# Softmax numerators split in SBUF and transposed by DMA instead of TensorE, with the weighted sum three tiles behind

**Profiler page.** How to read it: one execution, slowest core, us unless ns; L and a number is a source line. 1 busy time by engine, 2 the same in 40 slices (tenths; PEclk the granted TensorE clock), 3 DMA queues, 4 the chain that set the end, 5 groups by cost and what they waited for, 6 DMA issues and landing times. The chain is left out here.

```text
span 578.6 us, 13375 instructions; the slowest of 8 cores (575.2 to 578.6 us)
## 1 busy us (share of the span) xinstructions
PE 528.3 (91%) x5514; PEld 361.5 (62%) x5514; DVE 456.6 (79%) x737; ACT 379.1 (66%) x698; POOL 137.9 (24%) x182
## 2 busy tenths in 40 slices
PE   0039969899999999999999999999999999999997
PEld 0023534567776677777776677777777777777763
DVE  1498836777788878888888888888888888888872
ACT  2547343588867768777777777777677766666660
POOL 1275263010113424132131231212121311111000
PEclk9999868888888889999999999999999999999999
DMA  7933004001500210300011100130211221212112
GB/s 179 213 117 109 2 0 106 22 20 37 184 19 19 59 35 20 74 2 1 1 30 47 37 2 19 25 70 20 57 42 34 52 78 56 63 50 74 39 37 75
DMA packets 24766, 30.77 MB, mean 53 GB/s; under 512 B 4992, under 2 KB 17280, under 8 KB 24704
## 3 DMA queue, kind: packets, MB, share of 16 engines
q1 hardware_dynamic: 22544, 29.90, 19.6%
q10 hardware_dynamic: 2160, 0.01, 0.3%
HBM read 13.12 MB, written 4.19 MB: 30 GB/s over the span
## 5 line engine op out<-in xcount | busy, mean ns | idle before, releaser
L690 ACT ACTIVATE PT<-TP 128x512 f16<-128x512 f32 x256 | 139.9, 595 | 124.5 <-PE TP L455 124.4
L921 DVE SCALAR_TENSOR_TENSOR PT<-TP,PT 128x512 f16<-128x512 f32 x256 | 164.5, 684 | 44.3 <-ACT PT L690 43.7
L832 DVE TENSOR_REDUCE nmax<-SC 128x1 f32<-128x1024 f32 x128 | 156.4, 1222 | 20.6 <-PE SC L444 16.8
L613 ACT ACTIVATE Pr<-SC,nbias,sscale 128x1024 f32<-128x1024 f32 x128 | 154.5, 1207 | 2.2 <-DVE nbias L833 2.2
L455 PEld LDWEIGHTS TP<-id,Pr 128*128 128x128 f32 x1024 | 124.2, 144 | 28.0 <-issue 4.0
L455 PE MATMUL TP<-id,Pr 128*128 128x128 f32 x1024 | 138.1, 280 | 0.8 <-ACT Pr L613 0.8
L444 PE MATMUL SC<-QK 128*128 128x512 f16 x512 | 137.1, 393 | 1.7 <-DMA QK<-nat 1.7
L474 PE MATMUL AV<-V,PT 128*128 128x64 f16 x3072 | 113.2, 195 | 0.9 <-DVE PT L921 0.9
L474 PEld LDWEIGHTS AV<-V,PT 128*128 128x128 f16 x3072 | 109.8, 99 | 2.7 <-DVE PT L921 1.0
L423 PE MATMUL FB<-XN,Wqkv 128*128 128x512 f16 x360 | 99.4, 407 | 5.2 <-DVE yf L823 4.8
L983 POOL TENSOR_TENSOR nat<-yf,nat 128x512 f16<-128x512 f32 x30 | 34.8, 1160 | 221.3 <-ACT nat L656 221.3
(11 more groups left out here) (100 smaller groups left out, 387.2 us busy)
## 6 DMA issues: line engine op xcount, KB each, us to landing
QK<-nat SPq DMA_DIRECT2D x64, 128.0 KB, 2.4
xc<-in_x_dram SPq DMA_DIRECT2D x8, 512.0 KB, 6.1
QK<-nat SPq DMA_DIRECT2D x64, 64.0 KB, 2.0
xres<-in_x_dram SPq DMA_DIRECT2D x16, 256.0 KB, 3.0
out_dram<-xres SPq DMA_DIRECT2D x16, 256.0 KB, 2.0
QK<-in_L_conv_qkv_w_dram SPq DMA_DIRECT2D x6, 512.0 KB, 18.5
PT<-in_L_conv_proj_w_dram SPq DMA_DIRECT2D x1, 1024.0 KB, 20.9
V<-in_L_conv_gn_w_dram SPq DMA_DIRECT2D x1, 256.0 KB, 10.7
```

The lines of the kernel that those rows point to most:

```text
L613: nc.scalar.activation(Pr[:, i % 2], SC[:, i % 2, :], ACT.Exp, bias=nbias[:, i % 4:i % 4 + 1], scale=sscale[:, 0:1], accum_out=acc[:, (i / ...
L690: nc.scalar.activation(PT[:, i % 2, HI, c], TP[:, c], ACT.Copy, scale=PS) \
L832: chain(v.tensor_reduce(nmax[:, q:q + 1], SC[:, i % 2, :], AX.X, ALU.max, negate=True))
L921: v.scalar_tensor_tensor(PT[:, i % 2, LO, c], TP[:, c], PS, PT[:, i % 2, HI, c], ALU.mult, ALU.subtract).then_inc(pl_done, 1)
```

**Starting point.**

| | us |
|---|---|
| time, median of 3 runs (lowest, highest) | 579.27 (579.12, 579.52) |
| the profiled execution: span of its slowest core | 578.6 |
| spans of its 8 cores | 575.2 to 578.6 |
| TensorE matmul, busy | 528.3 (91%) |
| VectorE, busy | 456.6 (79%) |
| ScalarE, busy | 379.1 (66%) |
| GpSimd, busy | 137.9 (24%) |

**Computes.**

```python
xn = group_norm(x, groups=32) * gn_w[:, None] + gn_b[:, None]   # x: (16, 512, 1024)
qkv = einsum('oc,bct->bot', qkv_w, xn) + qkv_b[:, None]         # (16, 1536, 1024)
q, k, v = split(qkv.reshape(16 * 8, 3 * 64, 1024), 3, axis=1)
weight = softmax(einsum('bct,bcs->bts', q * scale, k * scale), axis=-1)
a = einsum('bts,bcs->bct', weight, v).reshape(16, 512, 1024)
out = x + einsum('oc,bct->bot', proj_w, a) + proj_b[:, None]
```

**Patch.** The numerators stay in SBUF. The factor 2^14, before applied when the transposed numerators were copied, goes into the exponent's bias. ScalarE copies the numerators (128x1024) to the fp16 HI part, and the LO part is subtracted by VectorE (the first 512 columns) and GpSimd (the other 512). SyncE issues two DMA transposes a tile, one of HI and one of LO, into one of four buffers. TensorE's transposes are gone, and the weighted sum of a tile runs three steps behind. The row sums come from a column of ones in V, so the exponential has no accumulated sum, and the reciprocals are taken from the weighted sum's PSUM tile. The four banks of PSUM that this touches are laid out anew, the residual has four slots instead of eight, three projection fillers move behind the loop, and several waits follow.

```diff
-PS = 2.0 ** 14
+LOG_PS = 14 * math.log(2.0)
...
+LAG = 3
+NPT = 4
+NPHL = 3
+DVE_LO = 512
+VW = 72
+SLOTS = 4
...
+def finished(n):
+    if not 0 <= n < IMAGES * STEPS:
+        return None
+    item, _, hi = portion(n // STEPS, n % STEPS)
+    return item if hi == 12 else None
+PROJ_ORDER = [item for item in FILLERS if item[0] == "proj"]
+FINISH = {finished(n): n for n in range(IMAGES * STEPS) if finished(n)}
+LOAD_AT = {FINISH[item] + 3: k + SLOTS for k, item in enumerate(PROJ_ORDER) if item in FINISH}
+BIAS_AT = {step + 2: k for step, k in LOAD_AT.items()}
 def group_of(b, g):
...
-        V = sb("V", [P, 2, 2, ST, C], F16)
-        PT = sb("PT", [P, 2, 2, ST, P], F16)
+        V = sb("V", [P, 2, ST * HEADS * VW + ST * C], F16)
+        PT = sb("PT", [P, NPT, 2, ST, P], F16)
+        PHL = sb("PHL", [P, NPHL, 2, T], F16)
...
-        xres = sb("xres", [P, 8, HALF], F32)
+        xres = sb("xres", [P, SLOTS, HALF], F32)
...
-        TP = ctx.enter_context(nc.psum_tensor("TP", [P, ST, P], F32))
-        AV = ctx.enter_context(nc.psum_tensor("AV", [P, 2, TG], F32))
+        AV = ctx.enter_context(nc.psum_tensor("AV", [P, 2, HALF], F32))
+        OT = ctx.enter_context(nc.psum_tensor("OT", [P, HALF], F32))
...
+            def turn_numerators(n):
+                wait(sp, av_tile, n - NPT + 1)
+                sp.wait_ge(ph_done, n + 1)
+                sp.dma_start_transpose(PT[:, n % NPT, HI], PHL[:, n % NPHL, HI]).then_inc(turned[n % NPT], 16)
+                sp.wait_ge(pl_dve, n + 1)
+                sp.wait_ge(pl_pool, n + 1)
+                sp.dma_start_transpose(PT[:, n % NPT, LO], PHL[:, n % NPHL, LO]).then_inc(turned[n % NPT], 16)
...
+            for n in range(IMAGES * STEPS):
+                turn_numerators(n)
+                item = finished(n - 2)
+                if item and item[0] == "qk":
+                    stack_qk(NUMBER[item], *item[1:])
+                elif item and item[0] == "proj":
+                    store(item)
+                if n in LOAD_AT:
+                    load_residual(LOAD_AT[n])
...
-            def transposes(b, i):
-                pe.wait_ge(e_done, b * STEPS + i + 1)
-                for half in range(2):
-                    wait(pe, pl_done, 2 * (b * STEPS + i) - 1 + half)
-                    for c in range(4 * half, 4 * half + 4):
-                        last = nc.tensor.transpose(TP[:, c, :], Pr[:, i % 2, c * P:(c + 1) * P], id32[:])
-                    last.then_inc(t_done, 1)
-            def weighted_sum(b, i):
+            def weighted_sum(n):
+                b, i = n // STEPS, n % STEPS
                 pair, _, a = tile_of(b, i)
-                h = 2 * pair + a
+                h, count, k = 2 * pair + a, n // 4, n % 4
                 if i == 0:
                     pe.wait_ge(filler_out, QKV_BEFORE[NUMBER["v", b, 7, 0]] + 1)
-                count = b * 16 + i // 4
-                if i % 4 == 0:
-                    wait(pe, on_done, count)
-                if i % 4 == 1:
-                    wait(pe, at_read, count)
+                    pe.wait_ge(ones_set, b + 1)
+                if k == 0:
+                    wait(pe, on_done, count - 1)
+                pe.wait_ge(turned[n % NPT], 32 * (n // NPT + 1))
                 for c in range(ST):
                     for pp, pv in PRODUCTS:
-                        last = nc.tensor.matmul(AV[:, 0, (i % 4) * D:(i % 4) * D + D], PT[:, i % 2, pp, c, :],
-                                                V[:, b, pv, c, h * D:(h + 1) * D],
+                        cols = D if pv == LO else D + 1
+                        v = VL[:, b, c, h] if pv == LO else VH[:, b, c, h, 0:D + 1]
+                        last = nc.tensor.matmul(SUMS[:, count % 2, k, 0:cols], PT[:, n % NPT, pp, c, :], v,
                                                 start=(c == 0 and pp == pv), stop=(c == ST - 1 and pp == LO))
-                if i % 4 == 3:
-                    last.then_inc(av_done, 1)
+                last.then_inc(av_tile, 1)
...
-                        pe.wait_ge(stat_read, 3 if i - 1 == MEAN_STEP else 4)
-                    if i > 0:
-                        weighted_sum(b, i - 1)
-                    elif b == 1:
-                        weighted_sum(0, STEPS - 1)
-                    if i % 4 == 1 and (b, i) != (0, 1):
-                        outputs_transposed(b * 16 + i // 4 - 1)
+                    if n >= LAG:
+                        weighted_sum(n - LAG)
+                    if n % 4 == 0 and n >= 8:
+                        if b == 0 and i - 1 in (MEAN_STEP, VAR_STEP):
+                            pe.wait_ge(stat_read, 3 if i - 1 == MEAN_STEP else 4)
+                        outputs_transposed(n // 4 - 2)
                     if b == 0 and i in (MEAN_STEP, VAR_STEP):
                         group_average(1, (i == VAR_STEP) * 1)
-            pe.wait_ge(pl_done, 2 * IMAGES * STEPS)
-            weighted_sum(1, STEPS - 1)
+            last = IMAGES * STEPS
+            weighted_sum(last - 3)
+            outputs_transposed(IMAGES * 16 - 2)
+            weighted_sum(last - 2)
+            for item in DRAIN_FILLERS:
+                pe.wait_ge(y_done, NUMBER[item])
+                filler(item)
+            weighted_sum(last - 1)
             pe.wait_ge(e_done, IMAGES * STEPS)
...
-            def numerators(b, i):
-                count = b * STEPS + i
-                act.wait_ge(nb_done, count + 1)
-                wait(act, t_done, 2 * count - 2)
-                if count == 1:
+            def numerators(n):
+                act.wait_ge(nb_done, n + 1)
+                wait(act, pl_dve, n - 1)
+                wait(act, pl_pool, n - 1)
+                if n == 1:
                     act.wait_ge(filler_out, len(HEAD_FILLERS))
-                nc.scalar.activation(Pr[:, i % 2], SC[:, i % 2, :], ACT.Exp, bias=nbias[:, i % 4:i % 4 + 1],
-                                     scale=sscale[:, 0:1],
-                                     accum_out=acc[:, (i // 4) % 2, i % 4:i % 4 + 1]).then_inc(e_done, 1)
+                nc.scalar.activation(Pr[:, n % 2], SC[:, n % 2, :], ACT.Exp, bias=nbias[:, n % 4:n % 4 + 1],
+                                     scale=sscale[:, 0:1]).then_inc(e_done, 1)
+            def numerators_hi(n):
+                act.wait_ge(e_done, n + 1)
+                if n >= NPHL:
+                    m = n - NPHL
+                    act.wait_ge(turned[m % NPT], 32 * (m // NPT + 1))
+                nc.scalar.activation(PHL[:, n % NPHL, HI], Pr[:, n % 2], ACT.Copy).then_inc(ph_done, 1)
...
-            numerators(0, 0)
             for b in range(IMAGES):
                 for i in range(STEPS):
-                    if i % 4 == 2 and (b, i) != (0, 2):
-                        outputs_read(b * 16 + i // 4 - 1)
-                    for half in range(2):
-                        c = slice(4 * half, 4 * half + 4)
-                        act.wait_ge(t_done, 2 * (b * STEPS + i) + 1 + half)
-                        nc.scalar.activation(PT[:, i % 2, HI, c], TP[:, c], ACT.Copy, scale=PS) \
-                            .then_inc(ph_done, 1)
-                    if i + 1 < STEPS:
-                        numerators(b, i + 1)
-                    elif b == 0:
-                        numerators(1, 0)
-                    item, _, hi = portion(b, i)
-                    if item and hi == 12:
+                    n = b * STEPS + i
+                    numerators(n)
+                    numerators_hi(n)
+                    if n % 4 == 1 and n >= 9:
+                        outputs_read(n // 4 - 2)
+                    item = finished(n - 1)
+                    if item:
...
-                v.tensor_scalar(nbias[:, q:q + 1], nmax[:, q:q + 1], sscale[:, 0:1], None, ALU.mult) \
+                v.tensor_scalar(nbias[:, q:q + 1], nmax[:, q:q + 1], sscale[:, 0:1], LOG_PS, ALU.mult, ALU.add) \
                     .then_inc(nb_done, 1)
-            def reciprocals(count):
-                dve.wait_ge(e_done, (count + 1) * 4)
-                v.reciprocal(rinv[:, count % 2, :], acc[:, count % 2, :]).then_inc(ri_done, 1)
+            def numerators_lo(n):
+                dve.wait_ge(ph_done, n + 1)
+                v.tensor_tensor(PHL[:, n % NPHL, LO, 0:DVE_LO], Pr[:, n % 2, 0:DVE_LO],
+                                PHL[:, n % NPHL, HI, 0:DVE_LO], ALU.subtract).then_inc(pl_dve, 1)
             def normalised_outputs(count):
-                dve.wait_ge(av_done, count + 1)
-                dve.wait_ge(ri_done, count + 1)
+                dve.wait_ge(av_tile, 4 * (count + 1))
+                chain(v.reciprocal(rinv[:, count % 2, :], SUMS[:, count % 2, :, D]))
                 wait(dve, ot_done, count)
-                v.scalar_tensor_tensor(on[:], AV[:, 0, :].rearrange("p (k d) -> p k d", d=D), 1.0 / PS,
-                                       rinv[:, count % 2, :].unsqueeze(2).to_broadcast([P, 4, D]),
-                                       ALU.mult, ALU.mult).then_inc(on_done, 1)
```

(146 more changed lines are left out.)

44 lines of the change are left out of this document (21 added, 23 removed).

**Outcome.** Slower: a run takes 3.9% more time than it did.

The changed kernel takes 602.47 us (median of 4 runs, 601.66 to 602.85) where the kernel before takes 579.39 us beside it: 1.039 times as long, 95% interval 1.038 to 1.041. It is 23 us slower, where 510 us was forecast. Where some runs of a kernel show the cores of one die at a lower granted clock and a longer time, the time given is the median of its other runs.

What follows compares the result with a forecast made beforehand. TensorE was taken to bound the attention loop at 3.45 us a tile, ScalarE next at 2.85; 0.60 us won over 128 tiles is 77 us, 8 given back: 579 - 77 + 8 = 510 us, range 480 to 700 us.

Steps and rivals of the forecast that it cites:

- the next pace: Attention loop without TensorE's transposes: ScalarE needs 2.76 us a tile, 2.85 with small gaps; 0.60 us a tile won.
- the sum: Engine work a tile in the attention loop: VectorE 2.56 us, ScalarE 2.76 us.
- VectorE's subtraction of 512 columns: Attention loop: one block of 512 columns instead of two, at 0.68 us a tile.
- the price of the transposes: Two DMA transposes of 256 KB a tile; no row has their price, a plain load lands in 3.0 us.
- three tiles of lag: Attention loop: the lag hides the 3.0 us latency of a 256 KB load if transfers overlap.
- The way to the other side: Transpose pair needs 4.4 us a tile in queue or DMA engines; 122 us added, near 700 us; slower had 0.43.
- otherwise light: SyncE's queue beside the transposes: light, yet shared with the loop's 108 stacking DMAs, four taking 2.56 us.
- the first image and the end together: ScalarE's second group norm passes in the first image and draining three tiles later: 8 us given back.

Runs made afterwards that it cites:

- its control: Changed kernel with the four residual slots in the free half of the input's tile, loads from tile 36 on: 609.0 us, 1.079 of the kernel before.
- the last four runs: On the changed kernel: one transpose a tile 597.2 us, residual slots moved 609.0, that plus lag of four 604.26, one short transpose 508.5; kernel before 564.8.

**Why the prediction was wrong.**

The main cause of the slowdown is the traffic of the transposes: it fills the 16 DMA engines, and their pace, about 3.7 us a tile, is slower than that of the TensorE-bound loop it replaced (3.58 us from 120 to 500 us). The numbers that show it: in the loop the DMA share (the mean busy share of the 16 engines) rose from 0.16 to 1.01. It stayed at 1.00 when the two transposes of a tile went as one, which gained some 5 us (597.2 us, on another chip). And plain DMAs added on another queue, 125 us of the 16 engines' time, made the kernel 128 us slower (730.9 us).

The prediction said that TensorE bounds the kernel before, at 3.45 us a tile, and that 1.05 us of that are transposes. The first holds: TensorE was busy for all of the loop before, and has idle time now. The second was a little high: with one transpose a tile of an eighth of one part, TensorE's busy time was 413.3 us where it was 528.3 us before, 0.90 us less a tile. In the changed kernel it fell by only 0.50 us a tile (to 464.0 us), with its clock granted at 0.86 instead of 0.95 in the loop.

It said that ScalarE sets the next pace at 2.85 us a tile, so that 77 us are won. As a bound of the compute engines this was near. With one transpose a tile of an eighth of one part, which takes away nearly all the traffic and half the issues, the kernel took 508.5 us where the kernel before took 564.8 us, 56 us less, with 3.09 us a tile in the loop. The engine was named wrongly: TensorE with 348 and VectorE with 340 of 380 us are busier there than ScalarE with 316, and 51% of the chain that ended last is VectorE's. VectorE is busy for 2.77 us a tile where the sum had 2.56, and ScalarE for 2.57 where it had 2.76. The term that was too small is VectorE's subtraction of 512 columns, put at 0.68 us; it took 1.00 us in the mean there.

The step that failed is the next one: that the price of the transposes could be left out of the sum, since a plain 256 KB load lands in 3.0 us and three tiles of lag would hide that latency if transfers overlap. The latency was near that, 3.3 us. But latency isn't what is paid when two transfers come every tile; it is the time of the engines. It can be worked out from the two pages: the queue took 88.3% of 601.1 us after and 19.6% of 578.6 us before, a difference of 417 us of all 16 engines, or 3.26 us for each tile's pair. With the loop's other DMA work, some 0.57 us a tile (a share of 0.16 of 3.58 us before), the sum is 3.8 us, near the 3.7 us that a tile takes. The 67.1 MB of the transposes so went at 161 GB/s, while the 29.9 MB of all the other traffic on that queue went at 264 GB/s; the transposes added 270,336 packets, 1,056 for each, and the count of packets under 512 bytes rose by the same 270,336. The Trainium skill, page "DMA: Bandwidth & Descriptors", section "Latency and other measured facts", has an effective 261 GB/s for a DMA transpose whose middle dimension is not contiguous. This case's 161 GB/s is lower, and the measurement decides.

The way to the other side was named rightly in kind, a pair that is too slow in the queue or the DMA engines, and TensorE waiting for it, but at 4.4 us a tile and 700 us. It was 3.7 us and 602 us, so the case that came true was a milder one, and it had 0.43 of the chances.

SyncE's queue is the second limit, close behind. Issuing a transpose keeps it for 1.26 us with 1024 columns and still for 1.18 us with 128. With the columns cut to an eighth, but both transposes kept, the time fell only to 572.6 us, as the queue then needed 3.45 us a tile. With the 0.16 us that two full transposes hold it longer, its own pace for the changed kernel is an estimated 3.6 us. One more small DMA a tile on that queue made the kernel 81.5 us slower. The prediction saw the queue as "otherwise light". How narrowly the DMA engines come before it is shown by no run apart: the one transpose of 2048 columns that replaced two still held the queue for 2.22 us.

The latency with three tiles in flight is not the cause. Four instead of three buffers of split numerators left 604.5 us and moved the wait from ScalarE to TensorE. A lag of four tiles with five buffers of transposed numerators took 604.3 us against 609.0 us of its control, and from the first to the last exponential 468.5 us against 467.8 us.

Of the 23 us, the loop between the first and the last exponential took 12.5, and the end of the kernel behind it 12: 6.6 us in which TensorE waits for the transposes of the last three tiles, and 4.9 us for one projection filler that was moved there and ran at the lower clock level. The start gave back 2. The prediction had put 8 us for the first image and the end together.

One result looks odd at first: one more DMA of 0.58 us a tile cost 0.64 us a tile, though the trace of the changed kernel has the queue waiting for 0.7 us of each. Much of such a wait lies inside the time that an issue takes anyway: in the changed kernel about half of the transposes had a wait, and yet the median of their times in the queue is 1.26 us for the LO part and 1.27 us for the HI part, against a least of 1.22 us. So the queue had far less idle time than the sum of its waits says. The estimate of 3.6 us for it, with 0.58 us and the 0.1 us between two issues, gives 4.3 us a tile, and 4.27 us were measured.

What stays open: why moving the residual's slots made the kernel slower (609.0 us), by some 5 us outside the loop. And the changed kernel itself was not timed on the chip of the last four runs, so that the few microseconds between it and them are not to be read.

**What to carry to other kernels.**

Before work moves to DMA, write a sum for the DMA engines as for any engine: bytes per tile divided by the rate of that kind of transfer, added to what the queue carries already, and compared with the time of a tile. Do the same for the queue that issues, since an issue has a price of its own that small transfers don't lower. Buffers and lag hide latency only; with a share of 1.00, deeper buffers gave nothing here. And when a wait ends with a transfer, take work away rather than only add it: two limits that lie close both charge for added work, and taking away one of them gives back no more than the distance to the other (some 5 us and 30 us here, against 94 us for both).

**What the runs showed of the hardware.**

A DMA transpose of 128x1024 fp16 within SBUF holds SyncE's queue for 1.26 us and lands after 3.3 us. One of 128x128 holds it for 1.18 us and lands after 2.3 us, and one of 128x2048 holds it for 2.22 us in the median (1.61 us at least) and lands after 4.8 us. A plain DMA of 64 rows holds the queue for 0.58 to 0.60 us.

The granted clock of TensorE in 120 to 500 us was 0.95 in the mean in the kernel before, 0.86 in the changed one and 0.98 where the transposes were nearly gone. It was low behind long waits, but not only there: in the kernel before it was 0.81 from 110 to 200 us, with TensorE busy for all of that time. After one wait of 7 us, which ended some 2 us after the stacking DMAs of the next queries and keys had been issued, the four score matmuls took 1.87 us, where they take 1.03 us at the full clock; the granted clock from 390 to 400 us was 0.60 in the mean, so part of that stretch ran at the level of 1.2 GHz:

```profile
394.83 1.87 PE L499 MATMUL SC<-QK 128*128 128x512 f16 x4 [7.02 <-issue]
...
398.83 1.03 PE L499 MATMUL SC<-QK 128*128 128x512 f16 x4
```

VectorE's and GpSimd's halves of the subtraction slow each other when they overlap. In the changed kernel VectorE's took 0.68 us at least and 1.64 us at most, GpSimd's 1.15 us at least and 1.62 us in the median. In the timeline, three pairs; VectorE starts first in the first of them, and GpSimd in the others:

```profile
383.34 0.69 DVE L893 TENSOR_TENSOR PHL<-Pr,PHL 128x512 f16<-128x512 f32 x1 [0.30 <-ACT PHL L675]
383.43 1.62 POOL L1041 TENSOR_TENSOR PHL<-Pr,PHL 128x512 f16<-128x512 f32 x1
...
400.62 1.16 POOL L1041 TENSOR_TENSOR PHL<-Pr,PHL 128x512 f16<-128x512 f32 x1 [7.57 <-ACT PHL L675]
...
401.29 1.03 DVE L893 TENSOR_TENSOR PHL<-Pr,PHL 128x512 f16<-128x512 f32 x1
...
406.49 1.15 POOL L1041 TENSOR_TENSOR PHL<-Pr,PHL 128x512 f16<-128x512 f32 x1 [1.55 <-ACT PHL L675]
...
406.79 1.41 DVE L893 TENSOR_TENSOR PHL<-Pr,PHL 128x512 f16<-128x512 f32 x1
```

In the first VectorE takes nearly its least time and GpSimd ends 1.02 us after it. In the others VectorE ends some 0.55 us after GpSimd, as if most of its work began only then. The Trainium skill, page "SBUF — State Buffer", section "Who interferes with whom", states that a VectorE operation with both inputs in SBUF contends with GpSimd's reads, and that the one that starts first blocks the other. The trace agrees: the one that started first kept its time, VectorE 0.69 us and GpSimd 1.16 and 1.15 us, and the other took longer.
